# Tensor product pass: GpSimd's pacing wait moved from the fifth gather of a group to the fourth, and put on other work

## What was changed

The wait ahead of gather 4 (the fifth) on the preceding group's sums goes. Ahead of gather 3 (the fourth) there is a wait on the semaphore that counts gathers 0 and 1 of the same group; its target is both of them landed. The wait at the head of the group stays.

```diff
                         pool.wait_ge(summed[u], START + t)
                         pool.sem_inc(group_begun, 1)
                         for j in range(J):
-                            if j == J // 2:
-                                pool.wait_ge(summed[(u - 1) % U], START + t + (1 if u else 0))
+                            if j == 3:
+                                pool.wait_ge(rows_loaded[u][0], t * (2 * DMA) + 2 * DMA)
                                 pool.sem_inc(paced, 1)
                             pool.indirect_dma_start(
```

## The program it belongs to

```python
h = relu(layernorm(x))
# layer 1: tensor product
i, j = edge_index
summand = tensor_product(h[i], edge_attr_9, [w0, w1, w2, w3, w4])
x = x + segment_sum(summand, j, num_segments=n) / sqrt(10)
```

## Where the time went without the edit

| what | value |
|---|---|
| time, median of three runs | 5527.97 us (5527.89 to 5528.3) |
| span of the profiled execution | 6606.6 us |
| gathers of this pass | first at 1131.7, last at 3208.7 us of the span |
| the same, GpSimd | 1344 gathers, 1269.1 us busy, 944 ns mean, 831.5 us idle ahead of them |
| TensorE busy in the pass, 1930 to 2130 us | 136.24 of 200 us, granted clock 0.83 |

### One profiled run, no edit

The page is one execution under the profiler, slowest core; times in us unless marked ns, Lnnn a source line. Parts: engine busy times, 40 slices in busy tenths (PEclk is TensorE's granted clock), DMA queues, the critical chain, the costliest instruction groups (busy, mean ns, idle before and its releaser), DMA issues. The chain is left out here.

```text
span 6606.6 us, 95908 instructions
## 1 busy us (share of the span) xinstructions
PE 4609.4 (70%) x26265; PEld 3641.2 (55%) x26265; DVE 2838.3 (43%) x8881; ACT 2280.0 (35%) x5530; POOL 3808.0 (58%) x3904
## 2 busy tenths in 40 slices
PE   3488884567767767666567777777777777558886
PEld 2265553555655655555556666666666666435554
DVE  7886454233333323332354444444444444432114
ACT  3444444111112212122355555555555555320003
POOL 0377663666666656566356666666666666466663
PEclk6699996788888888887755555555555555579888
DMA  1233333211211112111222222222222222154442
GB/s 49 64 130 134 136 129 97 50 47 47 48 47 47 47 46 48 45 47 47 46 68 65 67 68 64 70 66 65 71 65 67 68 64 70 37 173 145 145 139 70
DMA packets 357095, 495.29 MB, mean 75 GB/s; under 512 B 198005, under 2 KB 256838, under 8 KB 345798
## 3 DMA queue, kind: packets, MB, share of 16 engines
q0 software_dynamic: 122368, 254.08, 15.3%
q1 hardware_dynamic: 232046, 237.13, 11.6%
q10 hardware_dynamic: 2400, 0.57, 0.0%
HBM read 400.97 MB, written 90.25 MB: 74 GB/s over the span
## 5 line engine op out<-in xcount | busy, mean ns | idle before, releaser
L3524 POOL DMA_INDIRECT rows_l<-table,idx_l x1568 | 1482.3, 945 | 955.2 <-issue 416.9
L3027 POOL DMA_INDIRECT rows_l<-table,idx_l x1344 | 1269.1, 944 | 831.5 <-issue 375.5
L1654 POOL DMA_INDIRECT rows_l<-table,row_idx x896 | 938.8, 1048 | 514.0 <-issue 251.5
L3801 PE MATMUL banks_l<-wrow_l,hot_l 128*128 128x136 f32 x3136 | 819.3, 442 | 125.1 <-issue 75.6
L3801 PEld LDWEIGHTS banks_l<-wrow_l,hot_l 128*128 128x128 f32 x3136 | 737.2, 332 | 235.4 <-issue 214.9
L3247 PE MATMUL ps_l<-hoty_l,rows_l 128*128 128x144 f32 x2688 | 501.5, 315 | 301.7 <-DMA rows_l<-table,idx_l 191.9
L3247 PEld LDWEIGHTS ps_l<-hoty_l,rows_l 128*128 128x128 f32 x2688 | 425.8, 207 | 508.3 <-DMA rows_l<-table,idx_l 291.1
L3263 PE MATMUL pm_l<-w_mix,agg_l 128*128 128x128 f32 x3024 | 498.3, 335 | 12.0 <-issue 11.7
L3865 ACT ACTIVATE apart_l<-iota,rel_s_l 128x128 bf16<-128x128 f32 x1568 | 497.3, 387 | 10.1
L3263 PEld LDWEIGHTS pm_l<-w_mix,agg_l 128*128 128x128 f32 x3024 | 483.7, 251 | 14.9 <-issue 14.7
L1909 PE MATMUL pa_l<-pieces_l,h_nodes 128*128 128x384 bf16 x2156 | 432.9, 337 | 55.4 <-issue 46.6
(11 more groups left out here) (604 smaller groups left out, 7813.5 us busy)
## 6 DMA issues: line engine op xcount, KB each, us to landing
eT_l<-in_edges_laid SPq DMA_DIRECT2D x196, 256.0 KB
rows_l<-table,idx_l POOLq DMA_INDIRECT x2912
counts_table<-x_nodes SPq DMA_DIRECT2D x22, 1568.0 KB
x_nodes<-counts_table SPq DMA_DIRECT2D x22, 1568.0 KB
counts_table<-h_nodes SPq DMA_DIRECT2D x21, 1568.0 KB
h_nodes<-counts_table SPq DMA_DIRECT2D x21, 1568.0 KB
rows_l<-table,row_idx POOLq DMA_INDIRECT x896
table<-h_nodes SPq DMA_DIRECT2D x21, 448.0 KB
```

The costliest lines, as they stand in the source:

```text
L1654: pool.indirect_dma_start(out=rows[:, slot, j, :], out_offset=None, in_=table, in_offset=bass.IndirectOffsetOnAxis(ap=what[:, j:j + 1], ax ...
L3027: pool.indirect_dma_start(out=rows[:, u, j, :], out_offset=None, in_=table, in_offset=bass.IndirectOffsetOnAxis(ap=idx[:, u, j:j + 1], axi ...
L3524: pool.indirect_dma_start(out=rows[:, u, j, :], out_offset=None, in_=table, in_offset=bass.IndirectOffsetOnAxis(ap=idx[:, u, j:j + 1], axi ...
L3801: last = nc.tensor.matmul(p_sum[:, 0:WROW], hot[:, s, j, :], wrow[:, s, j, :], start=(j == 0), stop=(j == J - 1))
```

## A guess before measuring

The prediction took GpSimd and TensorE to pace each other in this pass. Some 210 us added by the new stop against perhaps 100 us of old waits removed made about 110 us slower, 5640 us, range 5410 to 5830.

## On the chip

New time over old: 1.0301, so slower.

| kernel | time, median (lowest to highest) |
|---|---|
| before | 5528.14 us (5527.89 to 5529.61) |
| changed | 5693.44 us (5688.44 to 5701.88) |

The ratio is 1.0301, 95% interval 1.0286 to 1.0315: the change costs 165.3 us.

What follows compares the result with a forecast made beforehand.

Steps and rivals of the forecast that it cites:

- GpSimd's shortest group is 10.0 us, eight times 1.25: GpSimd's gathers: 0.94 us of work and 0.30 us of issue each, so eight take at least 10.0 us.
- The new wait is not met when the third gather has ended, so GpSimd stops: Ahead of the fourth gather: second gather's rows land at about 3.9 us, third ends at 3.4 us; a stop every group.
- The stop adds 30 to 390 us, some 210 us in the middle: New wait, 168 groups: fourth gather 0.2 to 2.3 us late, 30 to 390 us added, some 210 us the middle.
- the upper end: Fourth gather 2.3 us late if a stop costs 2.6 instead of 0.3 us; 390 us over 168 groups.
- the lower end: Fourth gather at best 0.2 us late; 30 us over 168 groups.
- About 100 us of old waits come off: Removed wait on preceding sums: about 200 us in the profiled execution, perhaps 100 us of these saved in a timed run.
- The way to a faster kernel: GpSimd runs up to three groups ahead, hiding the stop; half of TensorE's 288 us row waiting goes: 5400 us; faster 0.32.

## Looking back

### Why the prediction was right, and where it was off

The direction, the range (5410 to 5830 us) and the mechanism of the loss held; the gain that was set against it did not come. The main cause of the 165.3 us is the stop that was forecast: GpSimd, which only issues gathers here, bounds this pass, and the new wait stops it in every group until its own second gather has landed and for 0.77 us more. The changed kernel's trace shows 168 such stops with 217.2 us; less the 0.30 us of idle that each gather has anyway, 217.2 - 168 x 0.30 = 167 us, which is the loss. With the same wait put one gather later the kernel took 5556.21 us (0.46% more than before), one gather earlier 5913.17 us (6.9% more), and with both the old and the new wait 5706.9 us.

Point by point:

- *GpSimd's shortest group is 10.0 us, eight times 1.25.* Right, and stronger than it was put: in a second profile of the unchanged kernel, as long as a timed run (5535.3 us), it runs at that floor throughout, 1684.7 us for 168 groups from the first gather to the last.
- *The new wait is not met when the third gather has ended, so GpSimd stops.* Right, in all 168 groups: the third gather ends about 2.2 us after the second one's start, and the second one's rows landed at the earliest after 2.38 us, in the median after 2.50 us. For the 84 gathers of this pass whose landing the profile gives by itself the median is 2.5 us too. The Trainium skill, "Perfetto Trace Analysis", section "DMA Instruction — SWDGE (GPSIMD)", says that the end shown for such an instruction is the end of writing descriptors, not of the data's movement; this trace agrees, with 0.94 us of row against 2.5 us to landing. By the Trainium skill, "DMA: Bandwidth & Descriptors", section "Anatomy of one DMA — SWDGE (gpsimd) path", 2.0 us plus the bytes over 436,000 give an estimate of 2.15 us for the 64 KB of a gather; measured are 2.5 us, and that decides.
- *The stop adds 30 to 390 us, some 210 us in the middle.* The range held; the middle was too high. Idle of 1.0 to 1.1 us in most groups, 1.29 us in the mean, makes 167 us. The 2.60 us of a stop for late sums, taken as the upper end, is what a late group shows here, not the usual one. At the lower end the forecast let the fourth gather start as soon as the rows had landed; in every group it started 0.77 us after that. In 79 of the 168 groups the rows were there before the fourth gather was due, 2.5 us after the second one's start, and it was late all the same. With the median landing just when the fourth gather was due, what a usual group loses is nearly all this 0.77 us.
- *About 100 us of old waits come off.* This is the step that missed. In the second profile of the unchanged kernel the old wait cost about 2 us in all, and with that wait taken out and nothing put in the kernel took 5528.6 us, 0.9997 of before. The waits for sums that the forecast read, 218.6 us in 65 waits, belong to a profiled execution a fifth longer than a timed run. In it 124 of the 168 fifth gathers stood idle for more than 0.35 us, in the second profile 2; allowing the waits at half was still far too much. With 167 added and 2 taken off the sum is 165, where the forecast had 210 - 100 = 110. Its two errors, 43 us too much added and 98 us too much taken off, went in opposite directions, the second being the larger; that the forecast time (5640 us) came so near to 5693.44 us is in part luck.
- *The way to a faster kernel: freed from the sums, GpSimd runs ahead of TensorE and ends half of the waiting for rows (5400 us, just outside the forecast's own range).* It cannot: GpSimd is the slower of the two. With no wait within the group TensorE still waited 354.8 us for rows in this pass, as against 367.3 us with the old wait. With the change it waits 463.9 us (each time by its matmuls).

### What to carry to other kernels

Before asking what a removed wait brings, see whether it is ever the last to be met: a wait whose gather shows the same 0.30 us of idle as all others costs nothing and brings nothing when it goes. Before adding a wait on an engine's own transfers, lay the landing (here 2.5 us, and 0.77 us more until the gather behind the wait starts) beside the steps that the engine can still issue in the meantime (here 1.25 us each); if it bounds the stage, what doesn't fit is paid in every group. One more gather ahead of the wait was enough here for 142 of 168 groups. And where the profiled span is well above the timed one, waits between engines in it are no measure of the timed run: single rows (0.94 us for a gather, 0.30 us between two, in both profiles of the unchanged kernel) held, sums of waits did not (218.6 us for the sums in one, 10.4 us in the other).

### What was not expected of the hardware

A stop is longer than the landing alone. In the changed kernel the gather behind the wait started 0.77 us after the semaphore had told of the landing, in all 168 groups, while a gather that had nothing to wait for started 0.30 us after the one before it. With the wait one gather earlier it was 0.77 to 0.79 us. What fills the 0.77 us the trace does not show.

And landings have a tail: in the changed kernel 29 of the 168 stops were above 1.7 us, up to 2.6 us. They hold a third of the loss (56 of 167 us), and with the wait one gather later such groups make some 19 of the 25 us that it still cost. What makes them late was not isolated. The late group whose fourth gather starts at 1922.99 us falls together with a load of edge values (144 KB) issued at 1919.20 us, but only 9 of the 29 have such a load issued within 1.5 us before or 2.5 us after the second gather's start, and so have 32 of the other 139; and the 29 are spread over all four row buffers.
